# Gated cross-attention: side work of a batch placed elsewhere among the groups

### What is the reference?

```python
# x (4, 512, 256), context (4, 1601, 256), mask (4, 512, 1601), 16 heads of 16
def attention(query, key, value, mask):
    Q, K, V = split_heads(query @ Wq + bq), split_heads(key @ Wk + bk), split_heads(value @ Wv + bv)
    energy = where(mask == 0, -1e9, einsum('bhqd,bhkd->bhqk', Q, K) * 16 ** -0.5)
    out = einsum('bhqk,bhkd->bhqd', softmax(energy), V)
    return merge_heads(out) @ Wo + bo

def ffn(x):            # bw = alpha * sign(w), alpha the mean of |w| over each row
    return gelu(x @ bw1.T + b1) @ bw2.T + b2

x = x + tanh(g_xattn) * attention(layernorm(x), context, context, mask)
x = x + tanh(g_ffn) * ffn(layernorm(x))
```

### What does the change do?

The last V and K jobs of a batch's preparation (key blocks 2 and 3, second half of the heads for K) and the second Q job go to the end of the list and beside the third group; the first Q job stays beside the second group. Loading the stacks of groups 0 and 1 waits only for the parts stored up to the first Q job. The mask conversions beside the very first group are placed from slot 16 in steps of 4 and not from slot 5 in steps of 5. In the last batch the weights' mean magnitudes (FA) go from the second group to the fourth, while the gates' products with the biases (GB) stay; the output projection's jobs are 8 slots apart and not 10, and the square root (PS) and the normalisation (PZ) come 9 and 8 slots earlier.

```diff
--- before.py
+++ after.py
@@ -87,19 +87,24 @@
     if b == B:
         return [("w", n, 0) for n in range(2 * DC)] + [("p", n, 0) for n in range((B - 1) * QT // 2)]
     blocks = range(len(KEY_BLOCKS))
-    tail = [("xT", 0, 0), ("xT", 1, 0), ("q", 0, 0), ("q", 1, 0)]
+    tail = [("xT", 0, 0), ("xT", 1, 0), ("q", 0, 0)]
     masks = [("sum", 0, 0), ("odd", 0, 0), ("row", 0, 0)]
     if b == 0:
         near = [[("cT", 0, kb), ("cT", 1, kb), ("k", 0, kb)] for kb in blocks]
         values = [[("v", pair[0], kb) for pair in pairs_of(kb)] for kb in blocks]
         jobs = near[0] + [("xT", 0, 0), ("xT", 1, 0), ("q", 0, 0)] + near[1] + values[0] + near[2] + values[1] + near[3]
         return jobs + masks + [("k", 1, kb) for kb in blocks] + [("q", 1, 0)] + values[2] + values[3]
-    jobs = []
+    jobs, late = [], []
     for kb in blocks:
-        jobs += [("cT", 0, kb), ("cT", 1, kb), ("k", 0, kb), ("k", 1, kb)] + [("v", pair[0], kb) for pair in pairs_of(kb)]
+        jobs += [("cT", 0, kb), ("cT", 1, kb), ("k", 0, kb)]
+        own = [("k", 1, kb)] + [("v", pair[0], kb) for pair in pairs_of(kb)]
+        if kb < 2:
+            jobs += own
+        else:
+            late += own
         if kb == 1:
             jobs += masks
-    return jobs + tail
+    return jobs + tail + [("q", 1, 0)] + late
 
 
 JOBS = [prepare_jobs(b) for b in range(B + 1)]
@@ -123,12 +128,13 @@
     if b + 1 < B:
         steps = pieces(b + 1)
         cut = steps.index(("J", b + 1, job(b + 1, "cT", 0, 2), 0))
-        for g, part in ((0, steps[:cut]), (1, steps[cut:])):
+        late = steps.index(("J", b + 1, job(b + 1, "q", 1), 0))
+        for g, part in ((0, steps[:cut]), (1, steps[cut:late]), (2, steps[late:])):
             for n, step in enumerate(part):
                 spot = n * 2 * KT // len(part)
                 put(g, 5 * (spot // 2) + (0, 2)[spot % 2], step)
         for n in range(len(M_PIECES)):
-            put(0, 5 + 5 * n, ("M", b + 1, n))
+            put(0, 5 + 5 * n if b else 16 + 4 * n, ("M", b + 1, n))
         put(1, 6, ("LN", b + 1))
         put(1, 21, ("XN", b + 1))
     else:
@@ -137,19 +143,20 @@
         put(0, 40, ("FS", 0))
         put(0, 42, ("FS", 1))
         put(0, 50, ("RC",))
-        put(1, 2, ("FA",))
+        put(1, 2, ("GB",))
+        put(3, 2, ("FA",))
         for n in range(2 * DC):
             put(1, 12 + 10 * n, ("J", B, n, 0))
         put(1, 20, ("PH",))
         for a in range(B - 1):
             put(2, 5 + 20 * a, ("PX", a))
         for n in range((B - 1) * QT // 2):
-            put(3, 5 + 10 * n, ("J", B, 2 * DC + n, 0))
-            put(3, 7 + 10 * n, ("J", B, 2 * DC + n, 1))
+            put(3, 5 + 8 * n, ("J", B, 2 * DC + n, 0))
+            put(3, 7 + 8 * n, ("J", B, 2 * DC + n, 1))
             if n % 2:
-                put(3, 8 + 10 * n, ("PN", n // 2))
-        put(3, 60, ("PS",))
-        put(3, 64, ("PZ",))
+                put(3, 8 + 8 * n, ("PN", n // 2))
+        put(3, 51, ("PS",))
+        put(3, 56, ("PZ",))
     return table
 
 
@@ -432,7 +439,10 @@
                     if b == 0:
                         first_stored(sp.wait_ge, g // 2)
                     else:
+
                         total = sum(len(SPLITS[a]) for a in range(1, b + 1))
+                        if g < 2:
+                            total = splits_before(b, job(b, "q", 0)) + 1
                         sp.wait_ge(parts_out[0], (total + 1) // 2 * SPLIT_OUT)
                         sp.wait_ge(parts_out[1], total // 2 * SPLIT_OUT)
 
@@ -659,11 +669,13 @@
 
                         pool.wait_ge(job_filled, len(JOBS[0]))
                         ones_beside(1)
-                    elif step[0] == "FA":
+                    elif step[0] == "GB":
                         pool.wait_ge(gates_ready, 1)
-                        pool.wait_ge(consts_in, 5 * 16)
+                        pool.wait_ge(consts_in, 4 * 16)
                         nc.gpsimd.tensor_scalar(w["bo"][:, :], w["bo"][:, :], w["gate"][:, 0:1], None, ALU.mult).then_inc(biases_gated, 1)
                         nc.gpsimd.tensor_scalar(w["b2"][:, :], w["b2"][:, :], w["gate"][:, 1:2], None, ALU.mult)
+                    elif step[0] == "FA":
+                        pool.wait_ge(consts_in, 5 * 16)
                         nc.gpsimd.tensor_scalar(w["a2"][:, :], w["a2"][:, :], w["gate"][:, 1:2], None, ALU.mult)
                     elif step[0] == "PX":
                         a = step[1]
@@ -1077,7 +1089,7 @@
                         a, t = i // 2, i % 2 * 2 + piece
                         if piece == 0:
                             pe.wait_ge(scaled, a + 1)
-                            pe.wait_ge(consts_in, 5 * 16)
+                            pe.wait_ge(consts_in, 4 * 16)
                         for k in range(HALVES):
                             last = nc.tensor.matmul(ps[:, bank, piece * D:(piece + 1) * D], heads[:, a, k, t * P:(t + 1) * P], w["wo"][:, k, :],
                                                     start=k == 0, stop=k == HALVES - 1)
```

### Where does the old version spend its time?

One profiled execution on the slowest core, in us unless ns is written; L12 is line 12 of the kernel. 1 busy time (PEld: TensorE's weight loads), 2 busy tenths in 40 slices (PEclk: granted clock), 3 DMA queues, 4 the chain that ended last, 5 costly groups with the idle time before them and its releaser, 6 DMA issues. The chain is left out here.

```text
span 982.8 us, 16023 instructions
## 1 busy us (share of the span) xinstructions
PE 878.7 (89%) x4928; PEld 365.2 (37%) x4928; DVE 699.3 (71%) x2460; ACT 563.9 (57%) x1037; POOL 277.6 (28%) x344
## 2 busy tenths in 40 slices
PE   5794699999995999999988999999898999959997
PEld 3441244343332343433333434333222332325666
DVE  3783488778883676788856877888678883255783
ACT  2211355667673556667655566767575777757460
POOL 9363431441101444241014442410000243010700
PEclk9886899999997999999989999999998999979999
DMA  7383932116605321238153110381700510010001
GB/s 273 105 183 91 175 100 90 48 38 127 127 2 118 119 67 57 57 85 145 29 118 119 34 32 17 87 143 28 182 9 5 175 48 13 1 55 23 22 22 44
DMA packets 49869, 78.96 MB, mean 80 GB/s; under 512 B 12492, under 2 KB 39248, under 8 KB 48336
## 3 DMA queue, kind: packets, MB, share of 16 engines
q1 hardware_dynamic: 43688, 66.14, 28.7%
q0 software_dynamic: 2368, 6.43, 1.9%
q10 hardware_dynamic: 3720, 5.24, 1.6%
HBM read 58.04 MB, written 19.55 MB: 79 GB/s over the span
## 5 line engine op out<-in xcount | busy, mean ns | idle before, releaser
L797 DVE CUSTOM_DVE_ANT_0 junk<-ps,bias 128x401 bf16<-128x401 f32 (+1 forms) x1024 | 533.4, 573 | 155.6 <-PE ps L1106 151.6
L755 ACT ACTIVATE probs<-ps 128x512 f32<-128x512 f32 (+1 forms) x832 | 447.6, 600 | 269.8 <-PE ps L1129 255.1
L1106 PE MATMUL ps<-kst,qst 112*128 112x401 bf16 (+1 forms) x1024 | 348.6, 346 | 23.7 <-DVE cmax L797 22.5
L1129 PE MATMUL ps<-qst,kst 128*128 128x512 bf16 (+1 forms) x832 | 318.4, 388 | 26.4 <-issue 14.4
L1146 PE MATMUL ps<-probs,vals 128*32 128x512 f32 (+1 forms) x1664 | 225.1, 614 | 3.0 <-ACT probs L755 3.0
L1106 PEld LDWEIGHTS ps<-kst,qst 112*128 112x128 bf16 x1024 | 100.5, 98 | 314.8 <-DVE cmax L797 255.7
L1129 PEld LDWEIGHTS ps<-qst,kst 128*128 128x128 bf16 (+1 forms) x832 | 83.6, 101 | 117.5 <-ACT probs L755 46.4
L797 DVE DVE_READ_ACCUMULATOR2_ANT cmax<- 128x1 f32 x1024 | 84.5, 82 | 0.0
L617 POOL TENSOR_SCALAR kp<-kf 128x512 bf16<-128x512 f32 (+1 forms) x31 | 41.1, 1327 | 151.0 <-ACT kf L723 131.2
L628 POOL DMA_DIRECT2D heads_d<-outs x16 | 10.2, 636 | 214.6 <-DVE outs L812 214.6
L1146 PEld LDWEIGHTS ps<-probs,vals 128*32 128x32 f32 (+1 forms) x1664 | 32.9, 108 | 62.0 <-issue 42.0
(11 more groups left out here) (153 smaller groups left out, 668.6 us busy)
## 6 DMA issues: line engine op xcount, KB each, us to landing
kst<-kparts_d SPq DMA_DIRECT2D x30, 400.2 KB
kparts_d<-kp SPq DMA_DIRECT2D x108, 64.0 KB
qst<-qparts_d SPq DMA_DIRECT2D x96, 64.0 KB, 2.4
kst<-kparts_d SPq DMA_DIRECT2D x30, 200.1 KB
c_s<-in_ctx_dram SPq DMA_DIRECT2D x11, 512.0 KB, 4.5
m_s<-in_mask_BxSxS_ik_dram SPq DMA_DIRECT2D x12, 401.0 KB, 4.7
m_s<-in_mask_BxSxS_ik_dram SPq DMA_DIRECT2D x12, 399.5 KB, 5.1
heads_d<-outs POOLq DMA_DIRECT2D x16, 256.0 KB, 2.5
```

Of the source, the lines that this page charges most:

```text
L755: nc.scalar.activation(probs[0:r, tile % PR, h, :], ps[0:r, BANK_S + n % RING_S, :], ACT.Exp, scale=SCALE).then_inc(exps, 1)
L797: nc.vector.tensor_tensor_reduce(junk[:, n % RING_C, 0:cn], ps[:, BANK_C + n % RING_C, 0:cn], bias[:, b % 2, qt, c0:c0 + cn], 1.0, LOWEST, ...
L1106: nc.tensor.matmul(ps[:, BANK_C + n % RING_C, 0:cn], qst[g][0:MAX_ROW, h, qt * P:(qt + 1) * P], kst[g][0:MAX_ROW, h, c0:c0 + cn], start=Tr ...
L1129: last = nc.tensor.matmul(ps[0:r, bank, :], kst[g][:, h, kt * P:kt * P + r], qst[g][:, h, :], start=True, stop=not mixed)
```

### What were the times without the change?

| | |
|---|---|
| median of 3 runs | 985.73 us (985.3 to 991.5) |
| the profiled execution's own time | 984.62 us |
| its span in the trace | 982.8 us |
| PE, DVE, ACT, POOL busy | 89%, 71%, 57%, 28% |
| mean granted clock | 0.954 |

### What was expected?

PE was taken as the limit in a batch's first two groups, PE and DVE pacing each other in the last two; 3 + 3 + 4 + 1.5 = 11.5 us, 985.7 to about 974.5 us, range 965 to 984.

### Did it help?

The edit cost 0.51% of the run time.

The kernel after takes 992.13 us in the median of 9 runs, the kernel before 986.14 us in 9 runs beside them; the ratio is 1.0051 with a 95% interval of 1.0029 to 1.0073. It is slower by half a per cent, where 974.5 us was forecast. The profiled execution took 992.72 us, its span 990.9 us, which is 8.1 us over the span of 982.8 us before.

What follows compares the result with a forecast made beforehand.

Steps and rivals of the forecast that it cites:

- Mask conversions: First group of the first batch: DVE's 9.94 us wait shrinks, a new one of some 5 us appears; 3 us won.
- Jobs moved beside the third group: Second group falls by what the third rises, less what fits PE's short waits there; 1 us a batch, 3 in all.
- The weights' sums: Last batch: two DVE sums ahead of the maxima hold PE about 4 us; beside the last group these 4 us go.
- The square root: Last batch: two table loads hold PE 3.00 us ahead of the last sum; nine slots earlier half, 1.5 us, is hidden.
- strongest way to the other side: Mask loads behind two K stores each, third groups stretching more, 5 us won in the last batch: 992 us.
- the mask term: Part of the 992 us case: later mask loads wait behind K stores, DVE waits 16 us where 11 stood.
- the third groups' term: Part of the 992 us case: third group stretches by what the second shrinks and 2 us a batch more.

### Why was the prediction wrong?

The forecast was 974.5 us with a range of 965 to 984; the kernel takes 992.13 us and is slower, 1.0051 (1.0029 to 1.0073) times the kernel before. The main cause is the first group's mask conversions at later slots: with only their slots put back, the kernel took 982.93 us, and with only their slots changed in the kernel before it took 995.10 us.

1. **Mask conversions: 3 us won were forecast, 9.2 us were lost (71.17 to 80.34 us in the first group).** This is the step that failed. The prediction had the mechanism: each mask load is issued in order behind a store of K parts that waits for POOL's split, the one long wait shrinks, and a new one of some 5 us appears near the seventh piece. The trace shows those two waits of DVE, 8.54 and 7.00 us, where 9.94 and 1.06 stood. The error was in the sum. A wait that shrinks because it begins later doesn't give back what a new one takes: together 15.5 us against 11.0. And the clock had no term. PE, which waits for DVE's maxima behind these conversions, fell to the half clock in both waits, the group's mean from 0.93 to 0.86, and the same 342 matmuls kept PE busy 63.33 us and not 59.12. Of these 4.2 us some 3.7 belong to the two waits, by an estimate from PE's busy time at the half clock. With the last two loads moved ahead of the stores the wait at the seventh piece was gone and the kernel took 980.86 us. The Trainium skill, TensorE: Matmul & The Clock Gate, section "HAM oscillation — how this bites in real kernels", tells of the same pattern: PE's wait for a transfer is followed by work at the halved clock. The trace agrees: the granted clock was 0.50 from 124.1 to 134.3 and from 151.4 to 158.2 us, and PE's two waits ended at 129.2 and 153.0.

2. **Jobs moved beside the third group: 3 us won were forecast; with their side effect they cost 3.8 us.** The premise was that the third group has a little room, since its matmul ends are modelled. It had none: PE was busy 38.20 of 38.30 us, its busy time rose by 7.3 us and the group by 7.6, and over three batches the third groups rose by 21.5 us while the second ones fell by 17.7. With the order of the jobs put back these six groups took 3.9 us less. The waits for DVE's maxima that the prediction counted there are those of weight loads, 0.8 us at most, and PE worked on through them. The rise is PE's work one for one. The fall was cut short by something the prediction did not look for: the thinner list of jobs put POOL's split of a K block beside DVE's normalisation of x at slot 21. The four operations took 2.58 us instead of 1.38, PE waited 1.86 us for the maxima behind them, and the clock fell: its mean over the group was 0.96. In batch 3 the group took 48.44 us so, 47.15 us in three kernels where the same wait stood and the clock stayed full, and 45.88 us with the normalisation at slot 30; so the wait and the clock's fall cost about 1.3 us each. With the normalisation there the second groups took 46.0 us each and the kernel 985.02 us. In that kernel the second and third groups of the three batches together take 274.6 us, against 279.0 before, so without the overlap they come out 4.4 us ahead. About 1.7 of that stands in one second group of the kernel before, 55.76 us where the other two took 54.1, with a granted clock of 0.97. So some 2.7 us are left, about the 3 forecast, but not from waits in the third group: PE's busy time fell by 8.1 us in the second group and rose by 7.0 to 7.3 in the third, and its idle time in the two hardly changed. Where the difference comes from isn't shown. Whether the later slot would also help the old order of jobs wasn't tried. The Trainium skill, SBUF — State Buffer, section "Who interferes with whom", says that DVE and GpSimd share a pair of ports, that DVE's `tensor_scalar` can take it, and that the one who comes second is held for the other's whole instruction. The trace agrees in part: one of the four operations took 1.32 us where 0.41 is usual, and the POOL operation beside it 1.15 us, but the first of the four took its usual 0.41 us with another POOL operation under way.

3. **The weights' sums: 4 us won were forecast, 7.1 us were.** The mechanism was right and the size short. The wait of 3.94 us that they caused for PE goes, and 3.0 us of PE's busy time with it (42.64 to 39.60 us for the same matmuls), because the clock no longer falls behind that wait. With the sums put back the group took 46.77 us again and the kernel 997.88 us. This is the same missing term as in point 1, with the other sign.

4. **The square root: 1.5 us won were forecast; the last group lost 1.1 us (41.54 to 42.60).** It was taken for half hidden nine slots earlier. PE still waited 2.21 us behind the two table loads of 1.28 us each, where it had waited 3.00. Its idle time in the group fell by 1.0 us, but the same 203 matmuls kept it busy 38.80 us and not 36.82, at a mean clock of 0.96 and not 1.00: before, the table loads stood at the group's end, and now matmuls at the half clock follow them in it. It is the missing term once more. With the weights' sums back in their old group the last group took 42.22 us, so 0.7 us belong to the square root's and the projection jobs' new places together. The clock falls right behind the square root's wait, but the two moves were not tried one by one.

The prediction also had a strongest way to the other side: mask waits of 16 us where 11 stood, third groups that stretch by what the second ones lose and 2 us a batch more, 5 us won in the last batch, and 992 us. The waits came to 15.5 us and the kernel to 992.13. That the total fits so well is in part luck: the mask term was 5 us without the clock and the first group lost 9.2, the third groups' term was 6 us and came to 3.8, and the last batch won 6.0 and not 5. The stated range, 965 to 984 us, left this way out. The forecast's own sum has a small slip as well: 985.7 less 11.5 is 974.2 and not 974.5.

### What carries over to other kernels?

Where loads and stores share an in-order issuing queue, a consumer's slot also sets the slot of the load after next: write down what stands ahead of each load before moving the consumer, and place it ahead of stores that wait for a slow engine. Price a PE wait with the matmuls at the half clock behind it, and look at what will stand behind it at its new place; here the two waits for mask loads cost about 3.7 us of that, by the estimate above, on top of 4.9. Thinning an engine's side work shifts everything else in the list, so look at which DVE and POOL operations will newly stand beside each other, and don't count on room in a group whose PE is busy 38.2 of 38.3 us.

### What was not expected of the hardware?

- In the third batch's second group PE's clock fell after a wait of only 1.86 us, with a shorter one of 1.19 us ahead of it: the group's mean was 0.96. The group kept 1.00 in three other kernels with the same steps in it (conversions put back, placed around the stores, and sums put back), and took 47.15 us where 48.44 stood. What decides between the two isn't shown.
- With the conversions placed around the stores, issuing one mask load of 0.4 MB took the sync queue 0.44 us at 107.31 and 4.46 us at 114.00, with the DMA engines nearly fully busy both times; the next stores were issued only behind it. What sets the two apart isn't shown.
- DVE's fp32 normalisation of a 128x256 tile took 0.40 us alone and up to 1.32 us beside POOL's split.
